# Context keys and values projected and split at the end of the stage ahead, key stacks made during the norm, masks of three heads put in banks ahead of their scores

### What does this kernel compute?

```
# L0 xattn (stage x0): 16 heads of 8, causal
h = norm(x);  q = h Wq + bq;  k = ctx Wk + bk;  v = ctx Wv + bv
x = x + softmax(mask(q k^T * 8**-0.5)) v Wo + bo

# L1 xattn (stage x1): 16 heads of 8, an additive 256x256 mask, scale 128**-0.5
x = x + softmax((q k^T + mask) * scale) v Wout

# L3 xattn (stage x3): two sets of queries and keys, 16 + 16 heads, one set of values
x = x + (softmax(q1 k1^T) v  -  lambda * softmax(q2 k2^T) v) Wproj + b
```

### Which lines change?

- The context's keys and values are projected earlier: for x0 within the recurrence of L0's first part (copied by VectorE), for x1 and x3 behind the last heads of the attention ahead, where `keep_warm` products were. x3's second keys are projected just ahead of the output projection.
- Key slot 0 is stacked between `norm_centre` and `norm_variance`, key slots 1 and 2 (x1, x0) or 1 to 3 (x3) after `norm_variance`, ahead of the query projection. Most `keep_warm` products there go.
- In x1 the masks of the first three heads are transposed into their banks around the query projection, not directly ahead of each score.
- VectorE copies the second of the four key slots in x1 and in x3's first keys, and ScalarE all others (before: VectorE copied every second one); the first query slot goes to bank 6, no longer bank 0.
- In x3 the slots of the second keys are interleaved with those of the first queries and the queue of slots in `heads_on_tensor` starts at 39, no longer 41; in `heads_on_tensor` and `heads_on_scalar` the leftover slots are taken in two steps. GpSimd, no longer VectorE, splits the second queries.

```diff
@@ -89,8 +89,8 @@
-def of_context(a):
-    return [("K", a, i, i, "SV"[i % 2]) for i in range(4)]
+def of_context(a, by_vector=()):
+    return [("K", a, i, i, "V" if i in by_vector else "S") for i in range(4)]
@@ -99,11 +99,16 @@
 def queries_of(a):
-    return [("Q", a, 0, 0, "S"), ("Q", a, 1, 2, "S"), ("Q", a, 2, 3, "S"), ("Q", a, 3, 5, "S")]
-
-
-SLOTS = (of_context(0) + queries_of(0) + of_tokens(1) + of_context(2) + queries_of(2) + of_tokens(3)
-         + of_context(4) + of_context(5) + queries_of(4) + [("Q", 5, i, 5 if i == 1 else 6, "S") for i in range(4)])
+    return [("Q", a, 0, 6, "S"), ("Q", a, 1, 2, "S"), ("Q", a, 2, 3, "S"), ("Q", a, 3, 5, "S")]
+
+
+def of_both_halves(a):
+    keys, queries = of_context(a + 1), queries_of(a)
+    return (of_context(a, (1,)) + keys[0:2] + queries[0:1] + keys[2:3] + queries[1:2] + keys[3:4] + queries[2:4]
+            + [("Q", a + 1, i, 7 if i == 2 else 6, "S") for i in range(4)])
+
+
+SLOTS = (of_context(0) + queries_of(0) + of_tokens(1) + of_context(2, (1,)) + queries_of(2) + of_tokens(3) + of_both_halves(4))
 AFTER_SCORES = (2, 3, 4)
@@ -440,10 +445,22 @@
+        def copy_in_queries(dve, a, queries, bias):
+            dve.wait_ge(queries_projected, a + 1)
+            nc.vector.tensor_scalar(QSPLIT[:, a % 2, 0, :], queries, bias, None, ALU.add).then_inc(queries_copied_in, 1)
+
+        def split_queries_by_gpsimd(pool, a):
+            parts = QSPLIT[:, a % 2]
+            pool.wait_ge(queries_copied_in, a + 1)
+            nc.gpsimd.tensor_tensor(parts[:, 1, :], parts[:, 0, :], top16(parts[:, 0, :]),
+                                    ALU.subtract).then_inc(queries_split, 1)
+            pool.wait_ge(queries_split, 2 * a + 1)
+            nc.gpsimd.tensor_tensor(parts[:, 2, :], parts[:, 1, :], top16(parts[:, 1, :]),
+                                    ALU.subtract).then_inc(queries_split, 1)
+
         def split_queries(dve, a, queries, bias):
             parts = QSPLIT[:, a % 2]
-            dve.wait_ge(queries_projected, a + 1)
-            nc.vector.tensor_scalar(parts[:, 0, :], queries, bias, None, ALU.add).then_inc(queries_copied_in, 1)
+            copy_in_queries(dve, a, queries, bias)
             dve.wait_ge(queries_copied_in, a + 1)
@@ -477,6 +494,8 @@
             wait_for_copies_out(pe, SLOTS[slot][3], slot)
+            if SLOTS[slot][0:2] == ("Q", 5):
+                pe.wait_ge(queries_split, 12)
             for part in range(3):
@@ -612,7 +631,7 @@
             wait_for_stacks(pe, n)
-            if masked and masked_by_tensor(n):
+            if masked and n >= first + 3:
                 mask_scores(n)
@@ -849,7 +868,6 @@
             slot += 1
-            keep_warm(pe, 3 if masked else 0, 7)
             for i in range(LEAD):
@@ -869,9 +887,10 @@
                     wait_for_copies_out(pe, TURNED_BANKS[2], slot)
-                    while slot < slots:
-                        stack(pe, slot)
-                        slot += 1
+                    for _ in range(2):
+                        if slot < slots:
+                            stack(pe, slot)
+                            slot += 1
                 if j == 1:
@@ -879,6 +898,11 @@
                 pair(pe, first + 4 * j + 2, first, end, causal, alibi, masked)
+                if j == 0 and slot < slots:
+                    stack(pe, slot)
+                    slot += 1
+                if j == 0:
+                    wait_for_copies_out(pe, 7, slot)
                 if j < groups - 1:
@@ -961,9 +985,10 @@
                 exponentials(act, n, scale, causal)
-                while i == 1 and slot < slots:
-                    copy_stack(act, slot)
-                    slot += 1
+                for _ in range(2 if i == 1 else 1 if i == 3 else 0):
+                    if slot < slots:
+                        copy_stack(act, slot)
+                        slot += 1
                 if i % 4 == 2 and i + 6 < count:
@@ -1393,11 +1418,17 @@
                     last.then_inc(product_ready, 1)
-                keep_warm(pe, 42, 7)
+                keep_warm(pe, 2, 7)
+                pe.wait_ge(weights_loaded[1], 16 * WEIGHT_PARTS)
+                pe.wait_ge(copied_by_scalar, 1)
+                project(pe, "x0_k", CTX, KEYS_AT, keys_projected)
+                project_values(pe, "x0_v", CTX)
+                keep_warm(pe, 32, 5)
                 pe.wait_ge(vector_ready, 1)
...
                         1)
+                pe.wait_ge(keys_copied_in, 1)
                 keep_warm(pe, 11, 7)
@@ -1417,24 +1448,20 @@
                         stop=True).then_inc(product_ready, 1)
-                pe.wait_ge(copied_by_scalar, 1)
+                pe.wait_ge(values_copied, 1)
                 keep_warm(pe, 10, 6)
...
                 norm_centre(pe, X[:, :])
-                pe.wait_ge(weights_loaded[1], 16 * WEIGHT_PARTS)
                 pe.wait_ge(first_constants_loaded, 16 * FIRST_CONSTANTS)
-                pe.wait_ge(copied_by_scalar, 1)
-                project(pe, "x0_k", CTX, KEYS_AT, keys_projected)
-                project_values(pe, "x0_v", CTX)
-                norm_variance(pe, 2)
-                keep_warm(pe, 12, 3)
                 pe.wait_ge(keys_split, 2)
                 stack(pe, 0)
+                norm_variance(pe, 2)
                 stack(pe, 1)
+                stack(pe, 2)
+                keep_warm(pe, 2, 7)
                 pe.wait_ge(normed, 3)
                 project(pe, "x0_q", XN, QUERIES_AT, queries_projected)
-                stack(pe, 2)
                 stack(pe, 3)
@@ -1498,28 +1525,31 @@
                 heads_on_tensor(pe, 16, 16, 2, 10, 16)
-                keep_warm(pe, 8, 0)
+                pe.wait_ge(heads_divided, 6)
+                project(pe, "x1_k", CTX, KEYS_AT, keys_projected)
+                project_values(pe, "x1_v", CTX)
                 turn_outputs(pe, OT[:, 0], 8)
-                keep_warm(pe, 3, 7)
+                keep_warm(pe, 3, 0)
                 project_outputs(pe, "a1_o", 1)
-                keep_warm(pe, 6, 7)
+                keep_warm(pe, 6, 0)
...
                 norm_centre(pe, X[:, :])
-                project(pe, "x1_k", CTX, KEYS_AT, keys_projected)
-                project_values(pe, "x1_v", CTX)
-                norm_variance(pe, 5)
-                keep_warm(pe, 12, 3)
                 pe.wait_ge(keys_split, 6)
                 stack(pe, 16)
+                norm_variance(pe, 5)
                 stack(pe, 17)
+                stack(pe, 18)
+                wait_for_copies_out(pe, 0, 19)
+                pe.wait_ge(mask_copied, 1)
+                mask_scores(32)
                 pe.wait_ge(normed, 6)
                 project(pe, "x1_q", XN, QUERIES_AT, queries_projected)
-                stack(pe, 18)
+                wait_for_copies_out(pe, 1, 19)
+                mask_scores(33)
+                mask_scores(34)
                 stack(pe, 19)
-                keep_warm(pe, 3, 7)
                 stack_by_part(pe, 20, 2)
-                pe.wait_ge(mask_copied, 1)
                 heads_on_tensor(pe, 32, 16, 3, 21, 24, masked=True)
@@ -1745,32 +1775,32 @@
                 heads_on_tensor(pe, 48, 16, 4, 26, 32, alibi=True)
-                keep_warm(pe, 8, 0)
+                pe.wait_ge(heads_divided, 14)
+                project(pe, "x3_k1", CTX, KEYS_AT, keys_projected)
+                project_values(pe, "x3_v", CTX)
                 turn_outputs(pe, OT[:, 0], 16)
-                keep_warm(pe, 3, 7)
+                pe.wait_ge(keys_copied_in, 5)
+                project(pe, "x3_k2", CTX, KEYS2_AT, keys_projected)
                 project_outputs(pe, "a3_o", 3)
-                keep_warm(pe, 6, 7)
+                keep_warm(pe, 6, 0)
...
                 norm_centre(pe, X[:, :])
-                project(pe, "x3_k1", CTX, KEYS_AT, keys_projected)
-                project_values(pe, "x3_v", CTX)
+                pe.wait_ge(keys_split, 10)
+                stack(pe, 32)
                 norm_variance(pe, 13)
-                pe.wait_ge(keys_copied_in, 5)
-                project(pe, "x3_k2", CTX, KEYS2_AT, keys_projected)
-                keep_warm(pe, 8, 3)
-                pe.wait_ge(keys_split, 10)
-                for slot in range(32, 36):
-                    stack(pe, slot)
+                stack(pe, 33)
+                stack(pe, 34)
+                stack(pe, 35)
                 pe.wait_ge(normed, 14)
...
                 pe.wait_ge(keys_split, 12)
-                for slot in range(36, 40):
-                    stack(pe, slot)
-                stack_by_part(pe, 40, 4)
+                stack(pe, 36)
+                stack(pe, 37)
+                stack_by_part(pe, 38, 4)
                 pe.wait_ge(queries_copied_in, 6)
-                heads_on_tensor(pe, 64, 32, 5, 41, 48)
+                heads_on_tensor(pe, 64, 32, 5, 39, 48)
                 nc.tensor.transpose(PS[:, 2, 0:128], W("f3_q"), K("ident"))
@@ -1867,11 +1897,10 @@
                 norm_square(act, PS[:, CENTRED, 0:T])
```

(47 more changed lines are left out.)

### What does the profiler show before the change?

How to read it: one execution, slowest core, us unless ns; L and a number is a source line. 1 busy time by engine, 2 the same in 40 slices (tenths; PEclk the granted TensorE clock), 3 DMA queues, 4 the chain that set the end, 5 groups by cost and what they waited for, 6 DMA issues and landing times.

```text
span 375.7 us, 8524 instructions; the slowest of 8 cores (373.0 to 375.7 us)
## 1 busy us (share of the span) xinstructions
PE 339.5 (90%) x2793; PEld 239.4 (64%) x2793; DVE 170.6 (45%) x442; ACT 174.1 (46%) x400; POOL 35.7 (10%) x102
## 2 busy tenths in 40 slices
PE   0979989989999899999998889989999999998986
PEld 0667766667665467666676676867665577544565
DVE  1432374254537524682235231535346426786423
ACT  1475456364416733253367324227026634677542
POOL 0640100042110101000001000000010011010000
PEclk9998999999999999999899999999999999999999
DMA  6999960000000000000000000000000000000000
GB/s 160 325 319 217 365 212 3 0 3 0 0 2 3 2 1 2 2 3 0 2 0 3 0 3 0 2 0 2 2 2 2 2 0 3 3 2 2 3 1 16
DMA packets 4634, 15.63 MB, mean 42 GB/s; under 512 B 651, under 2 KB 2603, under 8 KB 3952
## 3 DMA queue, kind: packets, MB, share of 16 engines
q1 hardware_dynamic: 4592, 15.08, 13.3%
HBM read 14.95 MB, written 0.13 MB: 40 GB/s over the span
## 4 chain that ended last, share of the span: by engine, by line
PE 77%; DVE 9%; issue 7%; ACT 5%; DMA 2%; DVEq 0%; SPq 0%; ACTq 0%
PE banks L386 9%; PE banks L473 9%; PE banks L657 5%; PE banks L767 5%; PE banks L567 3%; PE banks L398 2%; PE banks L391 2%; PE banks L650 2%; PE banks L1099 2%; PE banks L1152 2%; DVE maxima L990 2%; PE banks L1166 2%; PE banks L684 2%; PE banks L832 2%; DMA constants<-in_consts 2%
## 5 line engine op out<-in xcount | busy, mean ns | idle before, releaser
L386 PE MATMUL banks<-constants 128*128 128x256 bf16 x536 | 71.6, 280 | 0.0
L386 PEld LDWEIGHTS banks<-constants 128*128 128x128 bf16 x536 | 53.8, 102 | 12.9 <-issue 1.8
L990 DVE TENSOR_REDUCE maxima<-banks 128x2 f32<-128x512 f32 x73 | 47.4, 687 | 16.1 <-PE banks L567 11.1
L932 ACT ACTIVATE arena<-banks 128x512 f32<-128x512 f32 x76 | 42.8, 595 | 25.6 <-PE banks L684 22.0
L567 PE MATMUL banks<-key_stacks,query_stacks 64*128 64x256 bf16 x192 | 34.5, 268 | 1.0 <-ACT query_stacks L536 0.8
L657 PE MATMUL banks<-query_stacks,key_stacks 64*128 64x256 bf16 x192 | 30.1, 266 | 4.3 <-DVE maxima L990 3.1
L657 PEld LDWEIGHTS banks<-query_stacks,key_stacks 64*128 64x128 bf16 x192 | 14.2, 94 | 17.3 <-issue 17.0
L767 PE MATMUL banks<-arena,values_and_ones 128*32 128x256 f32 (+1 forms) x304 | 22.6, 381 | 0.0
L394 ACT ACTIVATE squared_tokens<-banks 128x256 f32<-128x256 f32 x13 | 5.0, 383 | 37.5 <-PE banks L391 37.5
L473 PE MATMUL banks<-query_parts,query_selectors 128*128 128x256 bf16 x144 | 20.8, 276 | 1.2 <-DVE query_parts L446 0.6
L536 ACT ACTIVATE query_stacks<-banks 128x512 bf16<-128x512 f32 (+1 forms) x26 | 13.4, 530 | 16.6 <-PE banks L473 16.3
(11 more groups left out here) (551 smaller groups left out, 640.7 us busy)
## 6 DMA issues: line engine op xcount, KB each, us to landing
weights<-in_w SPq DMA_DIRECT2D x2, 1378.0 KB, 28.9
weights<-in_w SPq DMA_DIRECT2D x1, 1636.0 KB, 18.7
weights<-in_w SPq DMA_DIRECT2D x1, 1635.5 KB, 13.2
alibi_offsets<-in_offsets SPq DMA_DIRECT2D x2, 512.0 KB
weights<-in_w SPq DMA_DIRECT2D x1, 962.0 KB, 25.5
weights<-in_w SPq DMA_DIRECT2D x1, 961.5 KB, 23.3
key_selectors<-in_kselect SPq DMA_DIRECT2D x1, 768.0 KB, 8.3
query_selectors<-in_qselect SPq DMA_DIRECT2D x1, 768.0 KB, 9.0
```

The costliest lines, as they stand in the source:

```text
L386: nc.tensor.matmul(PS[:, bank, 0:T], ONES16[:, 0:128], ONES16[:, 0:T], start=True, stop=True)
L932: nc.scalar.activation(PT[:, n % 8, :], turned_bank(n), ACT.Exp, scale=scale).then_inc(heads_raised, 1)
L990: last = nc.vector.tensor_reduce(top, source.rearrange("p (q k) -> p q k", q=TT), AX.X, ALU.max)
```

### How long did it take before?

| what | value |
|---|---|
| median of 3 runs | 377.95 us (377.55 to 378.06) |
| the profiled execution's own time | 377.24 us |
| span of its slowest core (first to last instruction) | 375.7 us |
| spans of its cores | 373.0 to 375.7 us |
| TensorE busy | 339.5 us (90% of the span) |
| VectorE busy | 170.6 us (45%) |
| ScalarE busy | 174.1 us (46%) |
| GpSimd busy | 35.7 us (10%) |
| chain that ended last | TensorE 77%, VectorE 9%, ScalarE 5%, issue 7% |
| `keep_warm` products in the chain (L386) | 9% of the span |
| `stack_part` products in the chain (L473) | 9% of the span |
| mean granted TensorE clock | 0.986 to 0.991 of full speed |

### What was predicted before the run?

TensorE's nearly gapless chain around the norms was taken as the bound in the touched stretches. Gains in x0, x1 (2.9 us) and x3 (2.9 us) summed to 6.9 us; with a little taken off, 371.6 us, range 369.4 to 375.2.

### Did it help?

Faster: a run takes 1.1% less time than it did.

The kernel got faster: 374.03 us (median of 4 runs) against 377.75 us, ratio 0.9886 with a 95% interval from 0.9862 to 0.9910. The profiled execution took 374.25 us; the spans of its cores run from 367.2 to 372.7 us (before: 373.0 to 375.7). The median of the eight spans fell from 374.6 to 369.8 us, by 4.8 us, but the slowest, which is what is timed, by 3.0 us. The ratio leaves out one disturbed run of 386.3 us, which the median of 4 still counts.

A forecast was written before the change was run, and what follows sets the result against it.

The forecast's parts named there:

- The wait for the query projection: x0, x1, x3: with stacks run during the norm, the query projection follows sooner, by 1.1, 1.0 and 2.4 us.
- Masks and one stack in x1 behind the queries: x1: one stack and six warm-up products go (0.6 us), three heads' masks move into query-split waits (1.3 us).
- The step that failed: x3: two second-half key stacks move behind the first scores, partly into waits for VectorE, 0.5 us more won.
- Nothing is added: Recurrence before x0: the inserted keys and values fall into its waits, so it gets no longer.
- The granted clock: x3's first pairs: fewer warm-up products lower TensorE's clock, part of the slower end at 380 us; slower had chance 0.07.

### Why the prediction had the way and most of the mechanism right, and the size too large

The change was forecast to take the kernel to 371.6 us; it took it to 374.03 us, from 377.75. (x0, x1 and x3 are the attentions to the context in the first, second and fourth layer, a1 and a3 the stages ahead of x1 and x3.) The main cause of the gain is what was forecast: in x0, x1 and x3 TensorE, which bounds the kernel, no longer has key stacks, masks and warm-up products standing between a finished norm, the query projection and the first scores. The masked attention x1 is the largest part: with its part of the change alone the kernel took 375.07 us against 378.01, 3.3 us less in that stage.

- The wait for the query projection. The forecast took 1.1 us off in x0, 1.0 in x1 and 2.4 in x3. Measured from the norm's centring product it was 0.98, 0.88 and 2.24 us. Right, with each a little too large: 4.1 for 4.5. In x3 the wait behind the key stacks is 1.6 of the 2.24 us; the other 0.67 is the norm itself, which ended 3.78 us after its centring and not 4.45, as ScalarE's copy of the second key projection no longer stands in it.
- Masks and one stack in x1 behind the queries. The forecast was 1.9 us, 1.3 of them for the masks of three heads; measured 2.22. With only the masks put back ahead of each score, the stretch was 1.97 us longer. The mechanism was right and the mask's price was too low: 0.45 us of issue was charged for each where moving it saved 0.66, as mask and score of one head in turn gave a head every 0.91 us. The stack and the warm-up products were priced too high, 0.6 us for 0.25, so that the nearness of 1.9 to 2.22 is in part luck.
- The step that failed: "Two second-half key stacks move behind the first scores; they are still TensorE's work, but part of it falls into waits for VectorE: 0.5 us more." Measured, x3 lost 1.03 us behind its query projection where 0.5 was to be won, so that x3 as a whole gained 1.2 us and not 2.9. No part of the moved work fell into a wait that was there anyway, up to the third pair: with the change the first scores came 3.99 us after the queries (5.53 before), but the second pair of heads after 13.42 us (13.25 before) and the third after 16.06 (15.13 before). With all second keys stacked before the queries again, these came after 12.92 and 14.80 us, the stretch fell by 1.14 us to 48.63, and the kernel took 372.08 us. In the new order a query slot shares its bank with the key slot just ahead and waits for ScalarE's copy of it, 0.30 and 0.52 us.
- "Nothing is added" in the recurrence was wrong by 0.48 us: from its input to its output projection it took 12.68 us and 12.20 before. With VectorE's copies of x0's keys and values moved behind the recurrence's last product it took 12.15 us. The copies themselves ended in time, 1.2 us ahead of VectorE's next product. What came late is the recurrence's last product on VectorE: it started 0.50 to 0.58 us after its inputs were done, and 0.10 before. The kernel before has such a pause of 0.51 us too, ahead of an addition outside the stretch; in both it is VectorE's 60th instruction that starts late. So by the traces the copies put in ahead brought into the stretch a pause that used to fall behind it; no run moved that place alone, and why the pause is there is open. The loss was hidden in the sum by a gain of 0.65 us behind x0's queries that was not forecast, which is luck; no run isolates that one. In the trace one stack and not two stands between x0's query projection and its first query slot.
- The granted clock. It was named for a slower end, at x3, through fewer warm-up products. x3 kept its full clock on every core, from its centring to its output projection. It was in the untouched stretch between x1 and a3 that the clock fell longer than before, to 0.76 over ten microseconds on the slowest core with 1.00 on another; the median core lost 1.11 us there, the mean of the eight 0.44.

The forecast's terms came to 6.9 us, and 6.35 were forecast. Take off 1.7 for x3 and 0.5 for the recurrence, add what was won beyond the terms (0.5 in x0, 0.2 in x1, 0.2 at the end of a1), and it is 5.6, the sum of the stretches without the one between x1 and a3. In the mean of the eight cores that one takes back 0.4 and all that is in none of these stretches 0.5, and the span fell by 4.7 (the median core's by 4.8). The slowest core fell by 3.0, since the cores now differ more in their clock (spans 5.5 us apart, 2.7 before), and the time, 3.7 us shorter, is the slowest core's. That the slowest core fell by less is the clock's doing is read from one execution before and one after and is not shown by a run of its own. The other executions bear out the lower clock, but less of the spread: over all cores it was 0.991 in seven executions of the kernel before and 0.988 in three of the changed one, with spans 2.4 to 4.1 us apart before and 3.7 to 5.5 after.

### What carries over to other kernels?

Work that depends on nothing near it is well moved to where the bounding engine would otherwise only be kept warm or wait (here, into a norm); but work deferred past the first results has to find a real gap there, and if it shares a buffer with what comes next it brings a wait of its own. Measure such an order at the second and third step of the pipeline, not at the first. An engine that is idle within a serial chain is not free to take work unmeasured: here instructions that ended in time still cost the chain 0.5 us, most of it by moving a pause of the engine onto it. Measure the chain from its first to its last link after every insertion, and look for an instruction that starts late though its inputs are done.

### What did the runs show of the hardware that was not expected?

- The same program at the same place got another clock on different cores of one execution. On core 5 the 33-column products issued every 0.22 us until 237.85 us and every 0.43 us from 238.09 on, as here:

```profile
237.63 0.39 PE L1238 MATMUL banks<-weights,arena 128*128 128x33 f32 x2
237.85 0.43 PE L1239 MATMUL banks<-weights,arena 128*128 128x33 f32 x2
238.09 0.61 PE L1240 MATMUL banks<-weights,arena 128*128 128x33 f32 x2
238.52 0.61 PE L1238 MATMUL banks<-weights,arena 128*128 128x33 f32 x2
...
241.08 5.08 PE L391 MATMUL banks<-constants 128*128 128x256 bf16 x28
```

 On core 2 the same 28 warm-up products took 3.22 us and not 5.08. Core 5 came to the fall with TensorE busy in 8.06 of the 8.09 us up to 238.09 by the profile, and core 2 ran the same narrow products with it busy in 7.98 of the 8.00 us up to 236.00. A busy TensorE in the profile is thus no warrant for the full clock. Why one core keeps it and another doesn't no run shows. The Trainium skill ("TensorE: Matmul & The Clock Gate", "What's actually happening") says that the chip passes all or half of TensorE's clock pulses depending on how busy it has been of late; the two levels agree with the doubled issue distance, 0.43 for 0.22 us.
- VectorE's instructions took longer beside GpSimd's, by up to 0.29 us for ones of 0.29 to 0.69 us. The Trainium skill ("SBUF — State Buffer", "SBUF: two separate sides") says that the two share a pair of ports that one instruction holds to its end, for VectorE instructions with two SBUF inputs or in a mode that uses both ports. The 0.68 for 0.43 us of the product of two SBUF tiles is in line with it; no run here tells it from another cause.
- VectorE's 60th instruction, semaphore waits counted, starts some 0.4 us late on every core, in five of the six kernels that were traced: 0.50 to 0.59 us after its inputs, where the instructions beside it take 0.10. It is the recurrence's last product with the change and the residual's addition before it. With the copies behind the recurrence the 60th is one of these copies, and no such pause shows. No run here shows the cause.
